# Fixed task tables for the first layer's engines, and key and query loads split by head group between the layers

### What is the reference?

```python
xn = layernorm(x)
# layer 0: 16 heads of 64, causal, keys and values from a latent of 128
latent = xn @ w_kv_down
k, v = split(latent @ w_kv_up); q = xn @ w_q
att = softmax(where(causal, q @ k.T * 64**-0.5, -inf))
x = x + (att @ v) @ w_out + fp4_linear(silu(fp4_linear(xn, w_gate)) * fp4_linear(xn, w_up), w_down)
xn = layernorm(x)
# layer 1: 16 heads of 8, relative bias, then a feed-forward with ternary weights
att = softmax((xn @ wq.T + bq) @ (xn @ wk.T + bk).T / 8**0.5 + bias)
x = x + (att @ (xn @ wv.T + bv)) @ wo.T + bo + ternary_ffn(xn)
```

### Which lines change?

The loop over steps is replaced, on TensorE, ScalarE and VectorE, by one table for each, which is walked once for every pair of heads; an entry names a task and how many pairs ahead or behind it belongs. In TensorE's table the value products of a pair stand in a run for units 0 to 3 and in pieces close together for units 4 to 7. The rings are handed out in the order of TensorE's table. Waits are added where the new orders need them. Between the layers the rows of the first loaded group of heads are loaded ahead of those of the last two, with a semaphore for each part, and TensorE waits for the part it needs. The six filler products behind the second layer's first maxima are taken out.

```diff
-            FFN0, FFN_EVERY = TPB, 7
...
-            def half_at(k):
...
+            TENSOR_PAIR = [
+                ("Q", 0, 1), ("scores", -1, 5, 1), ("V", 0, 0), ("tile gate", -1, 0), ("scores", -1, 6, 0), ("turned", -1, 3, 1), ("product", -1, 0, 0),
+                ("product", -1, 1, 0), ("product", -1, 1, 1), ("product", -1, 2, 0), ("product", -1, 3, 0), ("product", -1, 3, 1), ("tile hidden", -2, 1),
+                ("r", -1, 0), ("scores", -1, 7, 0), ("tile down", -2, 1), ("out", -2, 1), ("turned", -1, 4, 0), ("scores", -1, 7, 1), ("turned", -1, 5, 0),
+                ("out", -1, 0), ("scores", 0, 0, 0), ("turned", -1, 5, 1), ("V", 0, 1), ("tile up", -1, 1), ("scores", 0, 1, 0), ("turned", -1, 6, 0), ("K", 1, 0),
+                ("scores", 0, 1, 1), ("product", -1, 4, 0), ("product", -1, 5, 0), ("tile gate", -1, 1), ("scores", 0, 2, 0), ("turned", -1, 7, 0), ("K", 1, 1),
+                ("scores", 0, 3, 0), ("tile hidden", -1, 0), ("r", -1, 1), ("product", -1, 5, 1), ("product", -1, 6, 0), ("turned", -1, 7, 1), ("tile down", -1, 0),
+                ("turned", 0, 0, 0), ("scores", 0, 3, 1), ("turned", 0, 1, 0), ("Q", 1, 0), ("scores", 0, 4, 0), ("turned", 0, 1, 1), ("product", -1, 7, 0),
+                ("product", -1, 7, 1), ("tile up", 0, 0), ("turned", 0, 2, 0), ("scores", 0, 5, 0), ("turned", 0, 3, 0)]
+            SCALAR_PAIR = [
+                ("exp", 0, 3, 1), ("copy", 0, 1, 1), ("tile up", 0, 0), ("copy", 0, 2, 0), ("exp", 0, 4, 0), ("exp", 0, 5, 0), ("copy", 0, 3, 0), ("Q", 1, 1),
...
+            VECTOR_PAIR = [
+                ("K", 1, 0), ("invert", -1, 1), ("max", 0, 2, 0), ("copy", -1, 7, 0), ("copy", -1, 7, 1), ("hidden step", -1, 1, 1), ("max", 0, 3, 0), ("K", 1, 1),
...
+            def every_pair(table):
+
+                for it in range(-1, PAIRS + 2):
+                    for kind, ahead, *rest in table:
+                        pair = it + ahead
...
-                for k in range(STEPS0):
-
-                    later = k + AHEAD if k + AHEAD < UNITS else None
-                    if later:
-                        scores(later, (0,) if unit(later)[3] else (0, 1))
-                    if k < UNITS:
-                        turned(k, 0)
-                    if 0 <= k - BEHIND < UNITS:
-                        product(k - BEHIND, 0)
-                    if later and unit(later)[3]:
-                        scores(later, (1,))
-                    if 0 <= k - BEHIND < UNITS and unit(k - BEHIND)[3]:
-                        product(k - BEHIND, 1)
-                    others(half_at(k))
-                    if k < UNITS and unit(k)[3]:
-                        turned(k, 1)
-                    others(side_at(k))
+                for kind, *which in with_setup(TENSOR_PAIR, 0):
+                    if kind == "scores":
+                        k, h = which
+                        scores(k, (h,) if unit(k)[3] else (0, 1))
+                    elif kind == "turned":
+                        turned(*which)
+                    elif kind == "product":
+                        product(*which)
+                    else:
+                        others([(kind, *which) if which else kind])
...
-            qk_in = sem("qk_in")
+            qk_in = [sem(f"qk_in{n}") for n in ("second", "last")]
...
-                            src = rows[4:HEADS, f:f + 2].rearrange("(g m) r d t -> m (r d) g t", m=2)[a]
-                            sp.dma_start(dst[o:o + 2 * HD1, 1:QUADS, :, :].rearrange("r g h t -> r (g h) t").bitcast(F32), src).then_inc(qk_in, 16)
+                            src = rows[4 * g0:4 * g1, f:f + 2].rearrange("(g m) r d t -> m (r d) g t", m=2)[a]
+                            sp.dma_start(dst[o:o + 2 * HD1, g0:g1, :, :].rearrange("r g h t -> r (g h) t").bitcast(F32), src).then_inc(qk_in[int(g0 > 1)], 16)
...
-                sp.wait_ge(keys_saved, 32)
-                spread(ks_all, k_rows, (0, 0))
-                sp.wait_ge(queries_saved, 48)
-                spread(qs_all, q_rows, (0, 1))
+                for g0, g1 in ((1, 2), (2, QUADS)):
+                    sp.wait_ge(keys_saved, 32)
+                    spread(ks_all, k_rows, (0, 0), g0, g1)
+                    sp.wait_ge(queries_saved, 48)
+                    spread(qs_all, q_rows, (0, 1), g0, g1)
...
-                            pe.wait_ge(qk_in, 16 * LOADS)
+                            pe.wait_ge(qk_in[int(z > 1)], 16 * LOADS)
...
-                for n in range(6):
-                    nc.tensor.matmul(misc[:, 0:P], W2T[:, 0, :], W1T[:, 0:P], start=True, stop=True)
```

More of the change, by code:

```diff
@@ L236, in two_layers @@
             UNITS = PAIRS * TPB
-            AHEAD, BEHIND = 2, 1
-            STEPS0 = UNITS + 3
             assert sorted(ORDER) == list(range(TPB)) and TILES == TPB == PAIRS
@@ L256, in turn_tasks @@
                 return [(("T", k, part, n), a, o, e) for n, a in enumerate(heads)]
-            FFN0, FFN_EVERY = TPB, 7
[L261 to L266, removed]
-            def half_at(k):
[L271 to L291, removed]
-            order = {"wide": [("xn", 0), ("xn", 1), ("lat", 0), ("lat", 1), ("Q", 0, 0), ("Q", 0, 1)], "half": [("K", 0, 0), ("K", 0, 1), ("V", 0, 0), ("V", 0, 1)], "side": []}
@@ L295, in two_layers @@
-            for k in range(AHEAD):
-                order["wide"] += score_tasks(k)
-            for k in range(STEPS0):
-                if k + AHEAD < UNITS:
-                    order["wide"] += score_tasks(k + AHEAD)
-                if k < UNITS:
[L301 to L305, removed]
+            SETUP = {(("turned", 0, 0), ("copy", 0, 0)): ["bias0"], (("turned", 1, 1), ("copy", 1, 1)): ["bias1"],
+                     (("turned", 5, 0), ("copy", 5, 0)): ["xq0"], (("turned", 5, 1), ("copy", 5, 1)): ["xq1"],
+                     (("K", 2, 0), ("copy", 6, 0)): ["gate"], (("turned", 7, 0), ("copy", 7, 0)): ["up"],
+                     (("turned", 8, 0), ("copy", 8, 0)): ["down"], (("turned", 9, 1), ("copy", 9, 1)): ["w4"],
+                     (("turned", 10, 0), ("copy", 10, 0)): ["w1"], (("turned", 11, 0), ("copy", 11, 0)): ["w2"],
+                     (("turned", 13, 0), ("copy", 13, 0)): ["abs"]}
@@ new lines, in two_layers @@
+            TILE_AT = {(1, 0): 0, (2, 0): 1, (3, 0): 2, (4, 0): 3, (4, 1): 4, (5, 0): 5, (6, 0): 6, (7, 0): 7}
+            TENSOR_PAIR = [
[7 more added lines that the diff above has]
+                ("product", -1, 7, 1), ("tile up", 0, 0), ("turned", 0, 2, 0), ("scores", 0, 5, 0), ("turned", 0, 3, 0)]
@@ new lines, in two_layers @@
+            SCALAR_PAIR = [
+                ("exp", 0, 3, 1), ("copy", 0, 1, 1), ("tile up", 0, 0), ("copy", 0, 2, 0), ("exp", 0, 4, 0), ("exp", 0, 5, 0), ("copy", 0, 3, 0), ("Q", 1, 1),
+                ("V", 1, 0), ("tile gate", 0, 0), ("exp", 0, 5, 1), ("copy", 0, 3, 1), ("exp", 0, 6, 0), ("tile hidden", -1, 1), ("r", 0, 0), ("copy", 0, 4, 0),
+                ("exp", 0, 7, 0), ("exp", 0, 7, 1), ("copy", 0, 5, 0), ("copy", 0, 5, 1), ("exp", 1, 0, 0), ("V", 1, 1), ("tile up", 0, 1), ("exp", 1, 1, 0),
+                ("K", 2, 0), ("copy", 0, 6, 0), ("tile gate", 0, 1), ("exp", 1, 1, 1), ("copy", 0, 7, 0), ("exp", 1, 2, 0), ("K", 2, 1), ("tile hidden", 0, 0),
+                ("r", 0, 1), ("copy", 0, 7, 1), ("copy", 1, 0, 0), ("exp", 1, 3, 0), ("copy", 1, 1, 0), ("Q", 2, 0)]
@@ new lines, in two_layers @@
+            VECTOR_PAIR = [
+                ("K", 1, 0), ("invert", -1, 1), ("max", 0, 2, 0), ("copy", -1, 7, 0), ("copy", -1, 7, 1), ("hidden step", -1, 1, 1), ("max", 0, 3, 0), ("K", 1, 1),
+                ("tile down", -1, 0), ("hidden step", -1, 1, 2), ("copy", 0, 1, 0), ("max", 0, 3, 1), ("max", 0, 4, 0), ("copy", 0, 1, 1), ("Q", 1, 0),
+                ("invert", 0, 0), ("max", 0, 5, 0), ("copy", 0, 3, 0), ("hidden step", -1, 1, 3), ("normalise", -1, 1), ("max", 0, 5, 1), ("Q", 1, 1),
+                ("copy", 0, 3, 1), ("max", 0, 6, 0), ("hidden step", 0, 0, 1), ("max", 0, 7, 0), ("tile down", -1, 1), ("out", -1, 1), ("normalise", 0, 0),
+                ("max", 0, 7, 1), ("copy", 0, 5, 0), ("max", 1, 0, 0), ("out", 0, 0), ("hidden step", 0, 0, 2), ("max", 1, 1, 0), ("hidden step", 0, 0, 3),
+                ("copy", 0, 5, 1), ("max", 1, 1, 1)]
@@ new lines, in every_pair @@
+            def every_pair(table):
+                for it in range(-1, PAIRS + 2):
+                    for kind, ahead, *rest in table:
+                        pair = it + ahead
+                        if kind in ("tile gate", "tile up", "tile hidden", "tile down", "hidden step"):
+                            if (pair, rest[0]) in TILE_AT:
+                                yield (kind, TILE_AT[pair, rest[0]], *rest[1:])
+                        elif kind in ("scores", "turned", "product", "exp", "copy", "max"):
+                            if 0 <= pair < PAIRS:
+                                yield (kind, TPB * pair + rest[0], rest[1])
+                        elif int(kind in ("K", "Q", "V")) <= pair < PAIRS:
```

(98 more changed lines are left out.)

### Where does the old version spend its time?

One profiled execution on the slowest core, in us unless ns is written; L12 is line 12 of the kernel. 1 busy time (PEld: TensorE's weight loads), 2 busy tenths in 40 slices (PEclk: granted clock), 3 DMA queues, 4 the chain that ended last, 5 costly groups with the idle time before them and its releaser, 6 DMA issues. The chain is left out here.

```text
span 539.3 us, 9336 instructions; the slowest of 8 cores (531.1 to 539.3 us)
## 1 busy us (share of the span) xinstructions
PE 490.6 (91%) x3677; PEld 334.5 (62%) x3677; DVE 343.7 (64%) x531; ACT 315.5 (58%) x626; POOL 101.2 (19%) x110
## 2 busy tenths in 40 slices
PE   1699798899998999999999999997996999999995
PEld 1356686686686778678778778785444534545442
DVE  3458856857747847857875795755894455777400
ACT  1558576856755666757756756655431344655683
POOL 1015424301611612103012012121450000000000
PEclk9959899999999899999999999999997557999999
DMA  7613001400300300300300300950595000000000
GB/s 212 170 16 80 1 1 20 110 2 1 79 1 1 79 2 1 78 2 2 78 1 1 79 1 3 224 143 11 129 141 62 0 1 1 1 2 1 1 1 21
DMA packets 25423, 23.77 MB, mean 44 GB/s; under 512 B 11192, under 2 KB 21340, under 8 KB 25252
## 3 DMA queue, kind: packets, MB, share of 16 engines
q1 hardware_dynamic: 25268, 23.07, 19.7%
q10 hardware_dynamic: 112, 0.10, 0.1%
HBM read 12.44 MB, written 2.30 MB: 27 GB/s over the span
## 5 line engine op out<-in xcount | busy, mean ns | idle before, releaser
L615 PE MATMUL slot<-k_st,q_st 128*128 128x512 f32 (+3 forms) x384 | 110.4, 408 | 4.5 <-DMA k_st<-k_st 3.9
L784 ACT ACTIVATE prob<-slot,negmax 128x1024 f32<-128x1024 f32 (+7 forms) x128 | 94.5, 744 | 18.5 <-DVE negmax L945 12.3
L943 DVE TENSOR_REDUCE negmax<-slot 128x1 f32<-128x1024 f32 (+3 forms) x64 | 65.4, 1022 | 51.1 <-PE slot L617 50.6
L1756 DVE TENSOR_REDUCE nm_half<-slot 128x2 f32<-128x1024 f32 x64 | 75.2, 1221 | 34.1 <-PE slot L1452 24.3
L796 ACT ACTIVATE probT<-slot 128x512 f32<-128x512 f32 (+2 forms) x112 | 59.3, 546 | 61.5 <-PE slot L631 60.9
L1701 ACT ACTIVATE pT<-slot 128x1024 f32<-128x1024 f32 x64 | 63.7, 1026 | 52.5 <-PE slot L1486 49.0
L631 PE MATMUL slot<-ident,prob 128*128 128x128 f32 x576 | 84.0, 280 | 8.4 <-ACT r_sb L835 3.3
L615 PEld LDWEIGHTS slot<-k_st,q_st 128*128 128x128 f32 x384 | 65.3, 198 | 28.2 <-issue 19.5
L648 PE MATMUL yspace<-probT,v_sb 128*64 128x128 f32 x1152 | 77.5, 279 | 2.4 <-DVE y_sb L971 2.4
L631 PEld LDWEIGHTS slot<-ident,prob 128*128 128x128 f32 x576 | 63.8, 144 | 15.4 <-ACT r_sb L835 5.2
L648 PEld LDWEIGHTS yspace<-probT,v_sb 128*64 128x64 f32 x1152 | 62.0, 137 | 13.3 <-issue 10.5
(11 more groups left out here) (237 smaller groups left out, 643.0 us busy)
## 6 DMA issues: line engine op xcount, KB each, us to landing
k_st<-k_st SPq DMA_DIRECT2D x32, 256.0 KB, 3.9
band<-x_vals SPq DMA_DIRECT2D x1, 2048.0 KB, 15.5
band<-x_vals SPq DMA_DIRECT2D x1, 1792.0 KB, 20.7
ks_all<-k_rows SPq DMA_DIRECT2D x4, 384.0 KB, 10.8
wkv_all<-in_L_attn_w_kv_up_dram SPq DMA_DIRECT2D x1, 1024.0 KB, 9.9
k_rows<-k_out SPq DMA_DIRECT2D x2, 384.0 KB
qs_all<-q_rows SPq DMA_DIRECT2D x4, 192.0 KB, 17.2
q_rows<-q_out SPq DMA_DIRECT2D x3, 192.0 KB
```

The source lines that it names most:

```text
L615: nc.tensor.matmul(ps[:, base + o:base + o + m], q_st[it % 2][a][:, i * P:(i + 1) * P], k_st[it % 2][a][r][:, o:o + m], start=(r == 0), st ...
L784: op = nc.scalar.activation(prob_at(k)[:, a, 0:w], at_slot(task)[:, base:base + w], ACT.Exp, bias=negmax[:, pos, a:a + 1], accum_out=sums[ ...
L943: nc.vector.tensor_reduce(negmax[:, pos, a:a + 1], at_slot(task)[:, 0:w], AX.X, ALU.max, negate=True).then_inc(neg_ready, 1)
L1756: freeing(nc.vector.tensor_reduce(nm_half[:, h, :, p * QT + i], ring(("m", z, u))[:, :].rearrange("p (a t) -> p a t", t=BANK), AX.X, ALU.m ...
```

### How long did it take before?

| | us |
|---|---|
| time, median of 3 runs | 540.8 |
| profiled execution, time | 541.05 |
| its span, slowest core | 539.3 |
| spans of the eight cores | 531.1 to 539.3 |
| TensorE busy | 490.6 (91%) |
| VectorE busy | 343.7 (64%) |
| ScalarE busy | 315.5 (58%) |
| mean granted TensorE clock, slowest core | 0.941 |
| the same, fastest core | 0.966 |

### What was predicted before the run?

TensorE was taken to bound the kernel where the change acts. 540.8 - 5 (passage) - 7 (clock) - 7 (first layer) = 521.8 us; likeliest, with the clock dip gone, 519 us, range 508 to 533.

### What happened to the run time?

The kernel now needs 2.9% less time.

The changed kernel took 525.9 us (median; 541.0 us before): a ratio of 0.971, 95% interval 0.967 to 0.975, so 15 us less. Its profiled execution took 523.72 us; the spans of its cores are 515.2 to 521.9 us, where they were 531.1 to 539.3 us.

The account below looks back on a forecast made before the run.

Parts of the forecast that it names:

- The price of a segment: First layer: entering and leaving a segment of value products costs an estimated 0.2 us; from 64 to about 32 segments, 6 us.
- The waits in the steady pairs: First layer: TensorE's idle 1.15 us per 40 us leaves some 2 us more to win over the layer.
- new waits: First layer: some new wait in the fixed orders may take 1 us back, leaving 7 us gained there.
- The loads by group: Between the layers: the first group's rows, a third of the bytes, arrive before TensorE asks; about 5 us come out.
- the wait named: Between the layers: TensorE stands still for 4.83 us until the other heads' queries have landed.
- half a microsecond for the shift transfer: Between the layers: the small shift transfer still has to land, and half a microsecond of the gap is left for it.
- The six fillers: Between the layers: six filler products, 1.50 us, go too, as the next transpose's awaited step is nearly done by then.
- The clock: Behind the gap between the layers: half clock costs 5 to 14 us, back if no gap remains; 0.6, on average 7 us.
- the likeliest case: Whole kernel: the dip to half clock behind the gap between the layers does go, giving 519 us.
- The slower outcome that was feared: Every pair: copies wait for buffers, engines for each other; 3 us more in each of eight, dip stays, about 553 us.

### Why the direction was right, and which steps were off

The main cause of the 15 us is the grouping of the value products. With nothing else changed than that the same products stood again between other work, in nine segments a pair in place of four, the kernel took 536.2 us in place of 525.6 us, and the first layer ended at 371.9 to 376.7 us on the eight cores, as late as in the kernel before (370.0 to 374.2 us) and not at 358.7 to 362.5 us. Those are 72 segments in eight pairs; the change has 32 where the kernel before had 64, which makes about 10 of the 11.7 us by which the layer ends earlier in the mean of the cores. Without the runs the tables gain next to nothing, and the whole rest of the change, with the loads between the layers, comes to 4 us in that run. As a whole the gain in the layer is not in TensorE's waits: from 13 us to the end of the layer the slowest core did 2768 TensorE instructions in both kernels, its idle time there grew from 22.9 to 28.5 us, and its busy time fell from 336.2 to 319.2 us. With the products cut, the core of the same number was idle for 27.6 us and busy for 333.8 us, at a mean clock of 0.96 where the other two had 0.97.

**The price of a segment: the mechanism was right, its size too small.** The prediction took 0.2 us for entering and leaving a segment, 6 us for 32 fewer. The run with the products cut gives 12 us by the ratios and 12.9 us by the end of the layer for 40 segments, about 0.3 us each, so about 10 us for the 32 that the change takes away.
**The waits in the steady pairs: 2 us expected, about 10 us found, and lost again.** From 120 to 320 us the kernel before did 1623 TensorE instructions, the changed one 1810, and the changed one with its products cut 1714. So about half of the steady gain is the runs and the other half the order itself, some 10 us at about 9 instructions a microsecond. The prediction left 2 us to win, from an idle time of 1.15 us in 40 us; in these 200 us the trace of the kernel before books 7.3 us of idle time and that of the changed kernel 1.0 us, and where the rest of the gain lay is not shown. But it also gave only 1 us back for new waits, and the start of the layer gives back 10 us: from 13 to 120 us the changed kernel does 599 instructions where the one before did 687, and stands idle for 23.1 us where that one did for 12.2 us. The same table serves the first pair, where setup work sits in VectorE's order ahead of what TensorE needs; the largest single wait there is 4.14 us for a key projection's slot, and products of setup work wait about 9 us in sum where they waited about 2 us. The two errors nearly cancelled, which was luck, and the layer as a whole ended 11.3 us earlier where 7 us were forecast.

**The loads by group: the wait named went, and another took its place.** The 4.83 us wait for the queries is gone. The prediction left half a microsecond for the shift transfer; it cost 0.8 to 3.2 us on the eight cores, because the transfer of 8 KB in two pieces ran beside the loads of the last two groups, which the change still issues ahead of it. With those loads issued behind it, the step from its issue to the waiting product fell from 2.65 to 5.04 us on the eight cores to 2.05 to 2.14 us, and the wait to 0.2 to 0.3 us. The Trainium skill, DMA: Bandwidth & Descriptors, section Issuing engines are not separate DMA queues, says that transfers issued from different engines run on the same DMA engines and interleave; the two pieces of the transfer are issued from SyncE and ScalarE and the loads from SyncE, and that without the loads beside it the waiting product started within 2.14 us on every core agrees with that, though no run shows which piece came last. The six fillers, 1.5 us that were taken out as a saving, left 0.7 us of standing still as well. From the layer's end to the first product behind the shift transfer the slowest core took 43.8 us before and 41.0 us after: about 3 us out, not 5.

**The clock: the likeliest case did not come.** The prediction gave 0.6 that no gap would be left to lower the clock, and built its 519 us on that. It fell to 0.50 on all eight cores of the profiled execution, for 27 us on the slowest one, where it had been about 40 us. Standing still is what lowers it there: with the waits for the maxima and for the transfer filled by products that nobody reads, the clock held on seven of eight cores, and the kernel took 520.3 us; with the later loads and a few fillers together it held on seven again, and the kernel took 517.0 us where the changed kernel beside it took 524.8 us. So the passage had the gain that was forecast for it, but the change took only a part: with the tables alone and the passage as before, the ratio to the kernel before is 0.985, with all of the change 0.971, about 6 to 8 us for the passage, where the prediction had 12 us.

The time of 525.9 us lies in the range given, but less came out than was forecast (22 us in the likeliest case, 15 us measured). The slower outcome that was feared, copies and products waiting for each other in every pair, did not come: from 120 to 320 us the trace names one wait of TensorE, of 1.4 us.

What stays open: why one core still fell to half clock for 7 us in the run with later loads and fillers, with no more ahead of it than a wait of 0.42 us, which the cores that kept the clock show as well; what the fillers add to the later loads; and how the wins and losses of the order divide among its entries at the start of the layer, which was read from the traces and not tried.

### What carries over to other kernels?

Count how often TensorE goes in and out of products of another tile form, not only how long it is idle: the price sits between starts and shows up in no wait, and here the layer ended 11.3 us earlier while TensorE's idle time in it grew by 5.6 us. A table made for the steady state is also run by the first pair, so read the start of the stage by itself. When a load is taken off the path, look at what small transfer is next on it and what is queued ahead of that transfer; a wait that is only moved can cost the clock again.

### What did the hardware show that was not expected?

Short stand-stills came ahead of a long fall: core 4 of the changed kernel waited 0.7, 0.4 and 0.8 us within 4 us, and its clock then went from 1.00 to 0.50 at about 401 us. The same core in another run of the same kernel, with 0.7, 0.4 and 0.6 us of waiting at the same three places, kept 1.00. Once low, the clock stayed low for over 20 us in which TensorE was busy all the time, as these windows of core 4 show:

```profile
396.00:400.00 4.00, 2.45 (x17) 1.52 (x19) 3.24 (x5) 1.28 (x1) 0.00 (x0) 1.00 0.34 50
400.00:404.00 4.00, 4.00 (x20) 2.67 (x17) 2.62 (x3) 2.15 (x3) 0.00 (x0) 0.60 0.00 0
...
416.00:420.00 4.00, 4.00 (x22) 2.13 (x21) 2.45 (x2) 2.28 (x3) 0.00 (x0) 0.50 0.00 0
...
424.00:428.00 4.00, 3.99 (x28) 1.37 (x24) 2.62 (x3) 1.21 (x2) 0.00 (x0) 0.91 0.02 4
```
